# A two-layer graph network on one core: A + I in 256-column pieces, a round trip for x1, and output in whole batches

## The chip, the cores and the metric

One core of a Trainium2 chip runs the whole program. The metric is the device time of one execution in microseconds (us); the times below are a median of three runs and one execution that was profiled.

## What is computed

The input x holds 8 batches of 1024 rows with 128 features; adj is one 1024 x 1024 matrix for all batches. Cut to what matters:

```python
h  = relu(layernorm(x))
h  = relu(adj @ (h @ Wg0 + bg0));  h = relu(adj @ (h @ Wg1 + bg1))
for p in 1..4:                     # windows of p rows, an LSTM of p steps over each
    h[last row of each window] = lstm_last(Wih[p], Whh[p], windows of h)
x1 = x + h
f  = relu(layernorm(x1))
A_hat = dinv * (adj + I) * dinv    # dinv = rsqrt(column sums + row sums - diagonal)
hid = relu(batchnorm(A_hat @ f @ W1.T + b1))       # statistics over all 8 batches
out = x1 + batchnorm(hid @ W2.T + b2)              # statistics over all 8 batches
```

## The kernel before

Everything is written by hand for the five engines, with semaphores. TensorE (PE) multiplies in the reduced fp32 format and gets its accuracy from splitting each factor in a high and a low part: a product is hi x hi, hi x lo and lo x hi, accumulated in one PSUM bank. The adjacency matrix lies transposed in `adj_hi` and `adj_lo`, 8 tiles of 128 rows by 1024 columns each, and an aggregation runs over the 8 tiles `n` for each half `c` of 512 columns.

The program is a pipeline of periods (`periods`). In each, batch `front` does the two graph convolutions of the first network, the batch before it (`lstm`) goes through the 14 steps `k` of the LSTM (`STEPS`), the one before that (`ended`) gets its x1 (`residual`) and its second normalisation (`features`, giving `f_hi` and `f_lo`), and the one before that (`back`) does the aggregation of the second network (`normalised_hi`, `normalised_lo`), is scaled (`scaled_aggregate`) and gives its hidden layer (`hidden`). Periods 4 to 6 are a hardware loop, the others are written out. Period 8 has no `front`: there `back` is batch 5 and `late` is batch 6. Period 9 ends batch 6 and does batch 7 (`last_hi`, `last_lo`, `last_hidden`). On TensorE the order is fixed by `stage`: between step k and step k + 1 of the LSTM stands a fixed piece of the other batches' work.

The second network multiplies with adj + I. The kernel before keeps only adj and adds I as products of its own: `own_term` (L1097) follows the two 512-column products of `aggregate_hi` (L1092, L1093) for each of the four tiles whose diagonal block lies in this half, and precedes the one of `aggregate_lo` (L1107):

```python
pe.matmul(bank[:, i * P:(i + 1) * P], part[:, n, :], ident_r[:, :], start=False, stop=False)
```

So a batch has 8 such products with `f_hi` and 8 with `f_lo`, each of 128 columns and each with its own weight load.

x and later x1 of all 8 batches stay in `xa` (32 KB of each partition). The hidden layers of batches 0 to 3 are written to memory (`scratch`) as they come, and read back when the aggregations are done.

The start: SyncE (SP) issues the loads of adj, constants, weights and the first rows of adj, then waits for `blocks_masked`, which GpSimd (POOL) raises as it multiplies each 128 x 128 diagonal block with the identity (L460), since the buffers of adj are then free for x of batches 1 to 7. ScalarE (ACT) sums the rows (`sum_rows`) and writes the features of batch 0 (`last_features`).

The end: after batchnorm 1, TensorE makes 16 products of 512 columns with W2 (L1353) and VectorE (DVE) takes statistics of each (L1000) and keeps it in `z` (L1002). Then `batchnorm(1, ...)` makes scale and shift, with a power on POOL (L479) in the middle. The output runs in 16 half batches: ACT scales z (L635), TensorE transposes four blocks (L1052), DVE adds x1 (L1014) and SP stores 256 KB (L435), in hardware loops on all four.

## Time and profile before

| | |
|---|---|
| median of three runs | 697.39 us (696.31 to 698.31) |
| the profiled execution | 698.01 us |
| span of its trace | 695.9 us |
| PE busy | 660.1 us, 95% of the span, 3812 products |
| PE weight loads busy | 575.2 us, 83% |
| DVE busy | 501.4 us, 72% |
| ACT busy | 332.2 us, 48% |
| POOL busy | 40.7 us, 6% |
| memory read, written | 19.22 MB, 8.39 MB |

The span is what the trace covers; the 2.1 us between it and the execution's own time lie around it. Products overlap in the engine, and their ends are modelled. So what one costs in a stream is read from the starts of two that follow each other, and not from its duration.

### The profile page before, as it was taken

To read this page: it belongs to the slowest core of one execution; us is meant where nothing else is said; L and a number is where in the kernel's file an instruction comes from. 1 tells how busy PE (TensorE), PEld (TensorE's weight loads), DVE (VectorE), ACT (ScalarE), POOL (GpSimd) and SP (SyncE) were. 2 spreads that over 40 slices of the span, in tenths; PEclk is the share of its full clock that TensorE was granted. 3 is DMA by queue.
4 is the path that set the end of the run, shared out by engine and by line. 5 is a ranking of instruction groups with operands and counts; after the bars stand their busy time and mean duration, and the time that the engine had idled before them with its cause. 6 is when DMAs were issued, how large, how long until landed. Compare 5 with 4: busy or idle time off the path is not lost.

```text
span 695.9 us, 11744 instructions
## 1 busy us (share of the span) xinstructions
PE 660.1 (95%) x3812; PEld 575.2 (83%) x3812; DVE 501.4 (72%) x1353; ACT 332.2 (48%) x739; POOL 40.7 (6%) x53
## 2 busy tenths in 40 slices
PE   8698999989999999999999999999999999999976
PEld 7587788878898889889899899888988988888435
DVE  5577786778478767877677767866787477687675
ACT  5555445543444535454445445353545454531926
POOL 1111010011001100101001100110010001000000
PEclk9899999999999999999999999999999999999997
DMA  8860000000000100000000100010000000001506
GB/s 309 307 250 1 1 1 0 1 1 1 1 1 0 61 2 1 1 32 32 0 0 0 60 0 0 0 60 0 1 1 0 1 1 1 1 1 44 199 1 241
DMA packets 14426, 28.15 MB, mean 40 GB/s; under 512 B 2352, under 2 KB 3248, under 8 KB 14384
## 3 DMA queue, kind: packets, MB, share of 16 engines
q1 hardware_dynamic: 13952, 27.42, 10.7%
q8 instruction: 23, 0.38, 0.2%
q10 hardware_dynamic: 432, 0.20, 0.1%
q14 instruction: 19, 0.16, 0.1%
HBM read 19.22 MB, written 8.39 MB: 40 GB/s over the span
## 4 chain that ended last, share of the span: by engine, by line
PE 73%; DVE 12%; issue 7%; ACT 3%; POOL 0%; DVEq 0%; POOLq 0%; ACTq 0%
PE bank L1107 12%; PE bank L1022 11%; PE bank L1092 11%; PE bank L1093 11%; PE bank L1024 10%; PE bank L1023 10%; PE bank L1052 3%; PE bank L1085 2%; DVE rec L745 2%; ACT cell_tanh L520 2%; DVE state_hi L645 1%; DVE state_lo L647 1%; ACT gate L515 1%; PE bank L1101 1%; DVE cell L734 1%
## 5 line engine op out<-in xcount | busy, mean ns | idle before, releaser
L515 ACT ACTIVATE gate<-bank,bias 128x258 f32<-128x258 f32 (+1 forms) x392 | 171.1, 505 | 196.8 <-PE bank L1024 196.3
L1022 PE MATMUL bank<-state_hi,wih_hi 128*128 128x258 f32 (+1 forms) x392 | 121.2, 309 | 12.6 <-DVE state_lo L647 11.9
L1023 PE MATMUL bank<-state_lo,wih_hi 128*128 128x258 f32 (+1 forms) x392 | 117.7, 300 | 0.0
L1024 PE MATMUL bank<-state_hi,wih_lo 128*128 128x258 f32 (+1 forms) x392 | 117.5, 300 | 0.0
L1092 PE MATMUL bank<-adj_hi,y_hi 128*128 128x512 f32 x240 | 95.7, 399 | 0.0
L1093 PE MATMUL bank<-adj_lo,y_hi 128*128 128x512 f32 x240 | 95.3, 397 | 0.0
L1022 PEld LDWEIGHTS bank<-state_hi,wih_hi 128*128 128x128 f32 x392 | 73.8, 188 | 19.2 <-DVE state_lo L647 15.0
L745 DVE TENSOR_TENSOR rec<-gate,cell_tanh 128x258 f32<-128x258 f32 (+1 forms) x104 | 48.8, 470 | 54.4 <-ACT cell_tanh L520 54.4
L520 ACT ACTIVATE cell_tanh<-cell 128x258 f32<-128x258 f32 (+1 forms) x112 | 50.4, 450 | 72.4 <-DVE cell L734 51.0
L1023 PEld LDWEIGHTS bank<-state_lo,wih_hi 128*128 128x128 f32 x392 | 74.0, 189 | 2.6
L1024 PEld LDWEIGHTS bank<-state_hi,wih_lo 128*128 128x128 f32 x392 | 73.9, 189 | 0.0
L1022 PE MATMUL bank<-rec_hi,whh_hi 128*128 128x258 f32 (+1 forms) x224 | 66.0, 294 | 1.8 <-DVE rec_lo L647 1.7
L1024 PE MATMUL bank<-rec_hi,whh_lo 128*128 128x258 f32 (+1 forms) x224 | 65.6, 293 | 0.0
L1023 PE MATMUL bank<-rec_lo,whh_hi 128*128 128x258 f32 (+1 forms) x224 | 65.4, 292 | 0.0
L1107 PE MATMUL bank<-adj_hi,y_lo 128*128 128x512 f32 x240 | 61.3, 397 | 0.0
L729 DVE TENSOR_TENSOR cand<-gate 128x258 f32<-128x258 f32 (+1 forms) x56 | 25.3, 452 | 43.8 <-ACT gate L515 43.4
L1093 PEld LDWEIGHTS bank<-adj_lo,y_hi 128*128 128x128 f32 x240 | 45.5, 190 | 9.7
L1092 PEld LDWEIGHTS bank<-adj_hi,y_hi 128*128 128x128 f32 x240 | 45.5, 190 | 9.7
L1107 PEld LDWEIGHTS bank<-adj_hi,y_lo 128*128 128x128 f32 x240 | 43.9, 188 | 9.3 <-issue 0.5
L1092 PE MATMUL bank<-adj_hi,f_hi 128*128 128x512 f32 x112 | 46.7, 417 | 0.0
L1022 PEld LDWEIGHTS bank<-rec_hi,whh_hi 128*128 128x128 f32 x224 | 42.3, 189 | 2.8 <-DVE rec_lo L647 2.7
L1093 PE MATMUL bank<-adj_lo,f_hi 128*128 128x512 f32 x112 | 44.4, 396 | 0.0
(177 smaller groups left out, 1147.1 us busy)
## 6 DMA issues: line engine op xcount, KB each, us to landing
hidden_scratch<-hb SPq DMA_DIRECT2D x16, 256.0 KB, 2.0
hidden<-hidden_scratch SPq DMA_DIRECT2D x4, 1024.0 KB, 9.2
out_dram<-xa SPq DMA_DIRECT2D x16, 256.0 KB, 2.0
xa<-adj_t_dram SPq DMA_DIRECT2D x7, 512.0 KB, 9.0
xa<-x_dram SPq DMA_DIRECT2D x7, 512.0 KB, 8.6
rows_over_f<-adj_rows_dram SPq DMA_DIRECT2D x4, 512.0 KB, 7.4
gate<-adj_rows_dram SPq DMA_DIRECT2D x2, 512.0 KB, 6.9
xa<-x_dram SPq DMA_DIRECT2D x2, 256.0 KB, 3.3
```

Source lines behind the costliest of these rows:

```text
L515: act.activation(gate[:, q, st.own], gate_ps[q][:, 0:n], ACT.Tanh if q == CELL else ACT.Sigmoid, bias=bias[:, (st.p - 1) * GATES + q:(st.p ...
L520: act.activation(cell_tanh[:, st.own], cell[:, st.own], ACT.Tanh).then_inc(tanh_ready, 1)
L729: dve.tensor_tensor(cand[:, own], gate[:, IN, own], gate[:, CELL, own], ALU.mult).then_inc(cand_ready, 1)
L745: dve.tensor_tensor(rec[:, own], gate[:, OUT, own], cell_tanh[:, own], ALU.mult).then_inc(h_ready, 1)
L1022: pe.matmul(bank, a_hi, b_hi, start=first, stop=False)
L1023: pe.matmul(bank, a_hi, b_lo, start=False, stop=False)
L1024: return pe.matmul(bank, a_lo, b_hi, start=False, stop=last)
L1052: last = pe.transpose(banks[c][:, i * P:(i + 1) * P], tile(c * TPC + i), ident[:, :])
L1085: last = pe.matmul(small[c][:, i * P:(i + 1) * P], feat[:, n * P:(n + 1) * P], wg[:, which, :], start=True, stop=True)
L1092: pe.matmul(acc[c][:, :], hi[:, n, :], adj_hi[:, n, c * CH:(c + 1) * CH], start=n == 0, stop=False)
L1093: pe.matmul(acc[c][:, :], hi[:, n, :], adj_lo[:, n, c * CH:(c + 1) * CH], start=False, stop=False)
L1107: last = pe.matmul(bank[:, :], lo[:, n, :], adj_hi[:, n, c * CH:(c + 1) * CH], start=False, stop=n == NT - 1)
```

## The change

- `own_hi` and `own_lo` hold, for each tile n, the 256 columns of adj + I that contain the diagonal block. For an own tile each 512-column product becomes two of 256: one with the kept piece, one with the other 256 columns of the half. The products with the identity are gone.
- The pieces are made once: POOL adds I to each diagonal block before it masks it (8 operations more ahead of `blocks_masked`), ACT rounds the blocks (`own_rounded`), POOL subtracts (`own_rests`), and ACT copies the neighbouring blocks in period 1 (`own_rest`, 16 copies after steps 6, 7, 10 and 11). DVE waits for `own_ready` ahead of step 3 of period 1, since `own_blocks` lies over the recurrent buffers.
- To make room, `xa` holds five batches. x1 of batches 0 to 2 is stored to memory, x of batches 5 to 7 is loaded in its place, and x1 comes back behind the four loads of the hidden layers. `cand` is gone too: the LSTM's candidate is written over the cell gate.
- At the end, the last piece of z is kept after the statistics are handed to POOL, TensorE multiplies eight dummy blocks meanwhile (`stay_awake(2)`), and the output runs in ten pieces without loops: half batches for batches 0 and 7, whole ones of 1024 columns between, with two slots and two pairs of banks in turn.

The core of the diff:

```diff
@@ SP
-            for b in range(1, B):
+            for b in range(1, HELD):                       # HELD = 5
                 sp.dma_start(xa[:, b, :, :]..., x[b]...)
...
+            for j in range(2, SPILLED + 3):
+                out_b, hid_b = j - 2, j - 3
+                if out_b < B - HELD:
+                    sp.wait_ge(x1_ready, NC * (out_b + 1))
+                    sp.dma_start(x1_scratch[out_b], xa[:, out_b, :, :]...).then_inc(x1_stored, 16)
+                    sp.wait_ge(x1_stored, 16 * (out_b + 1))
+                    sp.wait_ge(f_scaled, out_b + 1)
+                    wait_past(sp, x_late_in, 16 * out_b)
+                    sp.dma_start(xa[:, out_b, :, :]..., x[HELD + out_b]...).then_inc(x_late_in, 16)
+                if hid_b >= 0:
...
+            for b in range(B - HELD):
+                sp.dma_start(x1_over_adj[:, b, :, :]..., x1_scratch[b]).then_inc(x1_back[b], 16)
-            with sp.Fori(0, B) as b:
-                for c in range(NC):
-                    sp.wait_ge(y_added, b * NC + c + 1)
+            for n, (b, chunks) in enumerate(out_pieces):
+                sp.wait_ge(y_added, n + 1)
...
@@ POOL
             for n in range(NT):
                 pool.wait_ge(adj_in[n], 16)
+                pool.tensor_tensor(own_blocks[:, n, :], adj_stage[n][:, n * P:(n + 1) * P], ident[:, :],
+                                   ALU.add).then_inc(own_step, 1)
                 pool.tensor_tensor(diag_blocks[:, n, :], ..., ALU.mult).then_inc(blocks_masked, 1)
+            def own_rests():
+                for i in range(2):
+                    pool.wait_ge(own_hi_set, i + 1)
+                    pool.tensor_tensor(on_diagonal(own_lo, i), blocks_of(i), on_diagonal(own_hi, i)..., ALU.subtract)
@@ ACT
                 sum_rows(range(5, NT))
+                own_rounded()
                 last_features(g, 1)
...
+                    if k in (6, 7, 10, 11) and front is not None and front.loop is None and front.base == 1:
+                        own_rest((6, 7, 10, 11).index(k))
@@ DVE
+                    if k == P2 and second:
+                        dve.wait_ge(own_ready, 2)
...
+                        if coming.base >= HELD:
+                            dve.wait_ge(x_late_in, coming.count(16, 16 * (1 - HELD)))
...
-                dve.tensor_scalar(piece, gate_ps[n % 4][:, :], bn2[:, 0, 0:1], None, ALU.add).then_inc(z_set, 1)
+                if n < B * NC - 1:
+                    keep_z(n)
-            batchnorm(1, zstats[:, :, :], bn2, 7, bn2_ready)
+            batchnorm(1, zstats[:, :, :], bn2, 7, bn2_ready, lambda: keep_z(B * NC - 1))
@@ PE
-            def own_term(bank, c, part, n):
-                if n // TPC == c:
-                    i = n % TPC
-                    pe.matmul(bank[:, i * P:(i + 1) * P], part[:, n, :], ident_r[:, :], start=False, stop=False)
+            def aggregate_own(bank, c, part, n, right, own, first=False, last=False):
+                if n // TPC != c:
+                    return aggregate(bank, c, part, n, right, first, last)
+                a = n % TPC * P // PAIR * PAIR                # PAIR = 256
+                z = PAIR - a
+                pe.matmul(bank[:, a:a + PAIR], part[:, n, :], own[:, n, :], start=first, stop=False)
+                return pe.matmul(bank[:, z:z + PAIR], part[:, n, :], right[:, n, c * CH + z:c * CH + z + PAIR],
+                                 start=False, stop=last)
...
+            def features_hi(bank, c, n):
+                aggregate_own(bank, c, f_hi, n, adj_hi, own_hi, first=n == 0)
+                aggregate_own(bank, c, f_hi, n, adj_lo, own_lo)
...
+            pe.wait_ge(z_set, B * NC - 3)
+            stay_awake(2)
+            for n, (b, chunks) in enumerate(out_pieces):
+                pe.wait_ge(y_set, n + 1)
+                wait_past(pe, y_added, n - 1)
```

TensorE, at the start of `normalised_hi` for half 0 in a period. Before, the tiles 0 to 3 take two products of 512 and one of 128 (two tiles shown):

```order
L1107 MATMUL bank<-adj_hi,y_lo 128x512 x8
L1092 MATMUL bank<-adj_hi,f_hi 128x512
L1093 MATMUL bank<-adj_lo,f_hi 128x512
L1101 MATMUL bank<-ident_r,f_hi 128x128
L1092 MATMUL bank<-adj_hi,f_hi 128x512
L1093 MATMUL bank<-adj_lo,f_hi 128x512
L1101 MATMUL bank<-ident_r,f_hi 128x128
```

The same place in the changed kernel:

```order
L1154 MATMUL bank<-adj_hi,y_lo 128x512 x8
L1163 MATMUL bank<-own_hi,f_hi 128x256
L1164 MATMUL bank<-adj_hi,f_hi 128x256
L1163 MATMUL bank<-own_lo,f_hi 128x256
L1164 MATMUL bank<-adj_lo,f_hi 128x256
L1163 MATMUL bank<-own_hi,f_hi 128x256
L1164 MATMUL bank<-adj_hi,f_hi 128x256
L1163 MATMUL bank<-own_lo,f_hi 128x256
L1164 MATMUL bank<-adj_lo,f_hi 128x256
```

An own tile goes from three instructions with 1152 columns to four with 1024; with `f_lo` it goes from two with 640 to two with 512. All the rest of TensorE's order in the periods stands where it stood.

VectorE, from the last two pieces of z to the output. Before:

```order
L1000 BN_STATS zstats<-bank 128x6
L1002 TENSOR_SCALAR z<-bank,bn_98 128x512
L979 BN_AGGR bnm<-zstats 128x2
L982 TENSOR_SCALAR bnv<-bnm 128x2
L987 SCALAR_TENSOR_TENSOR bnu<-bnm,bn_98,bnn 128x1
L991 TENSOR_TENSOR bns<-bnr,bn_98 128x1
```

In the changed kernel (`bnun` holds bnu and bnn):

```order
L1064 BN_STATS zstats<-bank 128x6
L1038 BN_AGGR bnm<-zstats 128x2
L1041 TENSOR_SCALAR bnv<-bnm 128x2
L1046 SCALAR_TENSOR_TENSOR bnun<-bnm,bn_100,bnun 128x1
L1060 TENSOR_SCALAR z<-bank,bn_100 128x512
L1051 TENSOR_TENSOR bns<-bnr,bn_100 128x1
L1053 SCALAR_TENSOR_TENSOR bnt<-bnr,bnun,bn_100 128x1
L1078 TENSOR_TENSOR x_over_adj<-bank,x_over_adj 128x512 x2
L1078 TENSOR_TENSOR x_over_adj<-bank,x_over_adj 128x1024 x2
L1078 TENSOR_TENSOR xa<-bank,xa 128x1024 x4
L1078 TENSOR_TENSOR xa<-bank,xa 128x512 x2
```

The last piece of z moved from ahead of the statistics' sum to behind it, into the wait for POOL, and the additions of the output stand in a row.

## Rows read from the trace of the kernel before

**Rows 1.** Windows: length, busy us (instructions) of each engine, PE clock, DMA share, GB/s.
```profile
120.00:600.00 480.00, 471.79 (x2834) 424.20 (x2832) 352.74 (x980) 226.89 (x542) 24.46 (x24) 1.00 0.03 9
643.00:652.00 9.00, 8.12 (x41) 5.18 (x40) 4.79 (x15) 7.63 (x11) 0.70 (x1) 1.00 1.03 389
...
674.90:678.70 3.80, 0.06 (x1) 0.00 (x0) 2.06 (x7) 0.81 (x2) 0.69 (x1) 0.91 0.00 0
678.80:684.80 6.00, 6.00 (x29) 6.00 (x30) 3.98 (x6) 6.00 (x9) 0.00 (x0) 0.50 0.40 155
684.90:691.50 6.60, 5.09 (x37) 3.68 (x35) 6.14 (x11) 4.52 (x7) 0.00 (x0) 1.00 0.82 318
```

**Rows 2.** Waits of PE between 180 and 556 us: total us, times, longest.
```profile
PE bank L1022 <- DVE unsplit L768: 0.4, 2, 0.2
```

**Rows 3.** Timeline of PE, tiles with f_hi (start, us, engine, line, operation).
```profile
255.92 0.45 PE L1092 MATMUL bank<-adj_hi,f_hi 128*128 128x512 f32 x1
...
256.44 0.22 PE L1101 MATMUL bank<-ident_r,f_hi 128*128 128x128 f32 x1
...
257.65 0.44 PE L1092 MATMUL bank<-adj_hi,f_hi 128*128 128x512 f32 x1
```

**Rows 4.** Timeline of PE, tiles with f_lo.
```profile
264.20 0.46 PE L1107 MATMUL bank<-adj_hi,f_lo 128*128 128x512 f32 x1
...
265.25 0.92 PE L1107 MATMUL bank<-adj_hi,f_lo 128*128 128x512 f32 x3
```

**Rows 5.** Timeline of PE, first and last of twelve products of 258 columns.
```profile
240.73 0.28 PE L1022 MATMUL bank<-rec_hi,whh_hi 128*128 128x258 f32 x1
...
242.04 0.28 PE L1024 MATMUL bank<-rec_hi,whh_lo 128*128 128x258 f32 x1
```

**Rows 6.** Timeline of PE in periods 8 and 9, what follows own tiles.
```profile
583.04 0.37 PE L1022 MATMUL bank<-state_hi,wih_hi 128*128 128x344 f32 x1
600.68 0.39 PE L1022 MATMUL bank<-state_hi,wih_hi 128*128 128x258 f32 x1 [0.68 <-DVE state_lo L647]
619.05 1.09 PE L1052 MATMUL bank<-ident,state 128*128 128x128 f32 x8
```

**Rows 7.** Timeline of DVE in periods 8 and 9, what those wait for.
```profile
582.32 0.43 DVE L647 TENSOR_TENSOR state_lo<-rec,state_hi 128x258 fp32r<-128x258 f32 x1
618.49 0.51 DVE L742 TENSOR_TENSOR state<-gate,cell_tanh 128x258 f32<-128x258 f32 x1 [0.49 <-ACT cell_tanh L520]
```

**Rows 8.** Timeline of all engines from the last piece of z to the output.
```profile
675.62 0.73 DVE L1002 TENSOR_SCALAR z<-bank,bn 128x512 f32<-128x512 f32 x1
...
677.56 0.16 DVE L991 TENSOR_TENSOR bns<-bnr,bn 128x1 f32<-128x1 f32 x1 [0.76 <-POOL bnr L479]
...
678.75 0.47 PE L1052 MATMUL bank<-ident,feat 128*128 128x128 f32 x1 [3.79 <-ACT feat L635]
```

**Rows 9.** Timeline of SP (its queue) and of DVE in the output.
```profile
680.92 12.88 SPq L435 DMA_DIRECT2D out_dram<-xa  x16
684.28 0.69 DVE L1014 TENSOR_TENSOR xa<-bank,xa 128x512 f32 x1 [0.16 <-PE bank L1052]
685.13 6.07 DVE L1014 TENSOR_TENSOR xa<-bank,xa 128x512 f32 x10 [0.15 <-PE bank L1052]
```

**Rows 10.** Groups by line and form, ACT from 640 us on: busy us, mean ns.
```profile
L628 ACT ACTIVATE hb<-hb,bnt,bns 128x1024 f32<-128x1024 f32 x2 | 2.4, 1224 | 0.0
```

**Rows 11.** Timeline of POOL, SP's queue, DVE and ACT in the first two periods.
```profile
24.73 2.95 POOL L460 TENSOR_TENSOR hb<-xa,ident 128x128 f32<-128x128 f32 x7 [15.65 <-DVE adj_lo L685]
28.11 0.40 SPq L415 DMA_DIRECT2D xa<-x_dram  x1
36.54 0.29 DVE L661 BATCH_NORM_STATS2 stats<-xa 128x6 f32<-128x128 f32 x1
46.67 0.66 ACT L545 ACTIVATE h<-bank 128x172 f32<-128x172 f32 x2 [1.75 <-PE bank L1107]
79.75 1.97 ACT L515 ACTIVATE gate<-bank,bias 128x344 f32<-128x344 f32 x4 [2.30 <-PE bank L1024]
```

More of the change, by code:

```diff
@@ L338, in program @@
         blocks_masked = sem("blocks_masked")
+        own_step, own_hi_set, own_ready, own_rest_set = (
+            sem("own_step"), sem("own_hi_set"), sem("own_ready"), sem("own_rest_set"))
+        x1_stored, x_late_in = sem("x1_stored"), sem("x_late_in")
+        x1_back = [sem(f"x1_back{b}") for b in range(B - HELD)]
         w_hi_ready, w_lo_ready = sem("w_hi_ready"), sem("w_lo_ready")
@@ L555, in last_features, with own_rounded, own_rest @@
                 ins.then_inc(h2_ready, 1)
+            def own_rounded():
+                act.wait_ge(own_step, NT)
+                for i in range(2):
+                    act.activation(on_diagonal(own_hi, i), blocks_of(i), ACT.Identity).then_inc(own_hi_set, 1)
+            def own_rest(q):
+                for own, half in ((own_hi, adj_hi), (own_lo, adj_lo)):
+                    for i in range(2):
+                        n, at = 2 * q + i, (1 - i) * P
+                        act.activation(own[:, n, at:at + P], half[:, n, q * PAIR + at:q * PAIR + at + P].bitcast(F32),
+                                       ACT.Identity).then_inc(own_rest_set, 1)
             def last_hidden_set(g):
@@ L630, in _ @@
             act.wait_ge(bn2_ready, 1)
-            def output(pair):
-                for n in range(OUT_SLOTS):
-                    wait_past(act, y_t, pair.count(OUT_SLOTS, n + 1 - OUT_SLOTS))
-                    act.activation(out_slot[n], z_pairs[:, pair.index, n * CH:(n + 1) * CH], ACT.Identity, scale=bns[:, 0:1],
-                                   bias=bnt[:, 0:1]).then_inc(y_set, 1)
-            output(Graph(0))
-            with act.Fori(0, B // 2 - 1) as i:
-                output(Graph(1, i))
+            for n, (b, chunks) in enumerate(out_pieces):
+                wait_past(act, y_t, n - 1)
+                width = len(chunks) * CH
+                act.activation(out_slot[n % 2][:, 0:width], z[:, b, chunks[0] * CH:chunks[0] * CH + width], ACT.Identity,
+                               scale=bns[:, 0:1], bias=bnt[:, 0:1]).then_inc(y_set, 1)
         @block.vector
@@ L1103, in aggregate_lo, with aggregate @@
-            def aggregate_lo(c, lo, tiles, bank, own=False):
-                for n in tiles:
-                    if own:
-                        own_term(bank, c, lo, n)
-                    last = pe.matmul(bank[:, :], lo[:, n, :], adj_hi[:, n, c * CH:(c + 1) * CH], start=False,
-                                     stop=n == NT - 1)
-                return last
+            def aggregate(bank, c, part, n, right, first=False, last=False):
+                return pe.matmul(bank[:, :], part[:, n, :], right[:, n, c * CH:(c + 1) * CH], start=first, stop=last)
@@ new lines, in aggregate_hi, with features_lo @@
+            def aggregate_hi(c, hi, tiles):
+                for n in tiles:
+                    aggregate(acc[c], c, hi, n, adj_hi, first=n == 0)
+                    aggregate(acc[c], c, hi, n, adj_lo)
+            def features_hi(bank, c, n):
+                aggregate_own(bank, c, f_hi, n, adj_hi, own_hi, first=n == 0)
+                aggregate_own(bank, c, f_hi, n, adj_lo, own_lo)
+            def features_lo(bank, c):
+                for n in ALL_TILES:
+                    last = aggregate_own(bank, c, f_lo, n, adj_hi, own_hi, last=n == NT - 1)
+                last.then_inc(agg_done, 1)
@@ L1175, in convolution_lo @@
                 pe.wait_ge(y_lo_set, g.count(2 * NC, which * NC + NC))
-                last = aggregate_lo(c, y_lo, tiles, acc[c])
+                for n in tiles:
+                    last = aggregate(acc[c], c, y_lo, n, adj_hi, last=n == NT - 1)
                 if NT - 1 in tiles:
@@ L1196, in normalised_hi @@
                     pe.wait_ge(f_hi_set, g.count(1, 1))
+                    if g.loop is None and g.base == 0:
+                        pe.wait_ge(own_ready, 2)
+                        pe.wait_ge(own_rest_set, 2 * NT)
                     wait_past(pe, h2_ready, at_most(g.count(NC, 2 * NC + c + 1), B * NC))
@@ L1201, in normalised_hi @@
                         pe.wait_ge(x1_ready, ended.count(NC, c + 1))
-                aggregate_hi(c, f_hi, tiles, own=True)
+                for n in tiles:
+                    features_hi(acc[c], c, n)
             def normalised_lo(g, c):
                 pe.wait_ge(f_lo_set, g.count(1, 1))
-                aggregate_lo(c, f_lo, ALL_TILES, acc[c], own=True).then_inc(agg_done, 1)
+                features_lo(acc[c], c)
             def hidden(g, n, front):
```

131 lines of the change are left out of this document (70 added, 61 removed).

## The prediction

> **What bounds the kernel now.** I read the windows by stage first. From 120 to 600 us TensorE is busy for 471.8 of 480 us, DVE for 353 and ACT for 227, and the DMA engines 3% of the time [rows 1]. A busy share of modelled products says little by itself, so I read who waits. Between 180 and 556 us, which are the periods 3 to 7 of 75.2 us each, TensorE waited 0.4 us in all [rows 2]. In these five periods its stream of instructions is the time, and every nanosecond taken out of it comes off the end, until another chain is late. In periods 8 and 9 fewer batches are in flight, and the waits are real [rows 6]. The end is another kernel: statistics, a power on POOL, then 16 half batches through ACT, PE, DVE and SP [rows 8, 9].
>
> **The products with I.** What a product costs is read from starts. Three tiles with `f_hi`, each two products of 512 and one of 128, take 257.65 - 255.92 = 1.73 us, so 0.577 us a tile [rows 3]. Three tiles with `f_lo` take 265.25 - 264.20 = 1.05 us, 0.350 us each [rows 4]. A product of 256 columns isn't in the trace, but one of 258 is: eleven starts in 1.31 us, 0.119 us each [rows 5]. Its operands and banks are of the same kind, so this is the value I take. Its lower bound is 256/258 of that, 0.118 us. Its upper bound is the mean of the two instructions of a `f_lo` tile, 0.350 / 2 = 0.175 us, where a long one stands beside one too short to cover a load [rows 4]. At 0.119 us, a `f_hi` tile costs 4 x 0.119 = 0.476 us (0.101 less) and a `f_lo` tile 2 x 0.119 = 0.238 us (0.112 less). With 8 of each, a batch saves 8 x 0.213 = 1.70 us: 0.40 for each half of `f_hi`, 0.45 for each half of `f_lo`. There is one more weight load a tile pair, but one fewer that only 128 columns cover, and those are the dear ones.
>
> What of it reaches the end:
> - Periods 3 to 7 (batches 0 to 4): all, 5 x 1.70 = 8.5 us. With the stream shorter, the recurrent chain (ACT, DVE, split) is the next to be late. No step loses more than 0.45 us of cover, and a chain that is late by less than that would already show as a wait now and then; there is next to none [rows 2]. I take no loss, and rival 3 prices one.
> - Batch 5, period 8: the first halves save 0.85. The second `f_hi` half is followed by step 7 at 583.04, whose `state_lo` ended at 582.32 + 0.43 = 582.75 [rows 6, 7]: 0.29 of 0.40 counts. Its `f_lo` half saves 0.45. Together 1.6 us.
> - Batch 6: the first half ends in a wait of 0.68 us for `state_lo`, which grows by what is saved [rows 6], so nothing; its `f_lo` half saves 0.45; the second half ends at the transposes of 619.05, whose state was ready at 618.49 + 0.51 = 619.00 [rows 6, 7]: 0.05. Its `f_lo` half lies ahead of the wait for batch 7's features: nothing. Together 0.5 us.
> - Batch 7: the first half is swallowed by the wait for the second four tiles; the rest is a chain of TensorE up to the last aggregate: 0.45 + 0.40 + 0.45 = 1.3 us.
>
> Sum: 8.5 + 1.6 + 0.5 + 1.3 = 11.9 us.
>
> The Trainium skill (TensorE: Matmul & The Clock Gate, Back-to-back issue gap) gives 134, 262 and 518 cycles for isolated products of 128, 256 and 512 columns at 2.4 GHz. By that a `f_hi` tile would go from 1170 to 1048 cycles and a `f_lo` tile from 652 to 524, together 0.10 us instead of 0.213, and the sum would have some 5.6 us here. The rows speak against it for the tile as it is now: 1170 cycles are 0.49 us, and it takes 0.577 [rows 3].
>
> **The making of the pieces.** POOL's 8 additions cost what its multiplications do, 2.95 / 7 = 0.42 us each [rows 11], so `blocks_masked` is complete 3.4 us later and SP's load of x of batch 1 goes from 28.11 to 31.5 us, with five loads of rows behind it. DVE reads x at 36.54, five us later; one load of 512 KB at 389 GB/s takes 1.35 us [rows 1, 11]. Hidden; without that cover up to 1.5 us. The two roundings on ACT, some 0.6 us each, lie in its wait of 1.75 us [rows 11]. The 16 copies in period 1 go in fours of some 1 us into waits of ACT of about 2 us, of which one is shown [rows 11]. DVE's wait for `own_ready` ahead of step 3 comes some 10 us after POOL could be done; behind it stand only the cells. I take zero, and 0 to 2 us for the range.
>
> **x1's round trip.** Three stores and three loads of 512 KB in periods 2 to 4, where the DMA engines are 3% busy [rows 1]. SP waits for `f_scaled` (step 7), and behind it stand the stores of the hidden layer, which come with step 9, so they aren't held up; DVE needs the new x two periods later. At the end three more loads (1.6 MB, 4 us) stand behind the four of the hidden layers, and 20 us ahead of their use. Zero. The candidate in the place of the gate changes no count.
>
> **The end.** The last z piece leaves the chain: 0.6 us less, since it fits in the 0.76 us wait for POOL [rows 8]. TensorE idles 3.79 us ahead of the output, and for the next 6 us it is granted 0.50 [rows 1, 8], the level of 1.2 GHz. With the dummy products the idle time is about 2 us, and I expect 2.4 GHz, so the first addition starts some 0.4 us earlier still, at about 679.0 on this clock. Then DVE adds two halves, and a whole batch every 1.2 us: twice 6.07 / 10, as long as the 1.22 us of an ACT instruction of 1024 columns [rows 9, 10]. It would be done at 689.8, against 685.13 + 6.07 = 691.2. SP is what ended last before: 16 stores took 12.88 us, 0.80 each, and the span ended 2.1 us after the last [rows 9]. Ten stores without a loop aren't late. But the data is: 3.67 MB wait for the first whole batch, done at about 682.5, and at the 389 GB/s of the hidden layers' loads [rows 1] they need 9.4 us, so they end at 691.9 and the span 1.5 us later, at 693.4. The whole end gives 2.5 us: at least 1.0, at most 3.6 where DVE is the limit and not the DMA.
>
> **The sum.** 698.01 - 11.9 - 2.5 = 683.6 us for a run like the profiled one. That stands 0.6 us above the median, well within the spread of the three runs; I take half of it off and forecast **683.3 us**.
>
> **The rivals.**
> 1. *The short product pays more.* Two pieces write one bank in turn, and their cost may be between 0.119 and 0.175 us. At 0.137 a batch saves 8 x (0.927 - 0.822) = 0.84 us, half: with the end 2.5 us, 698 - 5.9 - 2.5, about 689.5. For it: no product of 256 columns is in the trace. Against: 258 is as near as a row can be. 6%.
> 2. *The other side: the piece costs over 0.154 us*, the price at which six of them are the 0.927 us of a tile pair now. At 0.20 us it is 64 x (1.20 - 0.927) = 17.5 us more and 2.5 less at the end: 713 us. It would take a penalty for half a bank; nothing in the rows shows one. 2%.
> 3. *The recurrent chain takes the place.* A wait of 0.5 us at one or two steps of each of the five periods gives 3 us back: 686.5. For it: periods 8 and 9 have such waits. Against: 0.4 us of them in 376 us [rows 2]. 10%.
> 4. *The output stays cold.* TensorE is granted 1.2 GHz for the first 6 us as now, half batches come every 0.85 us, and the end gives 1.3 us instead of 2.5: 684.5. 14%. The Trainium skill (TensorE: Matmul & The Clock Gate, Part 4) says that transposes don't count as work for the clock; then it would never rise, and the end would give 0.7 us. The trace disagrees: it rose at 684.9 with nothing but transposes since 678.8 [rows 1].
> 5. *The start is late*, as x, rows or the roundings come on the path: 1.5 us, 684.8. 8%.
>
> The forecast has the other 60%. It, 4 and 5 lie between 681 and 686.5 with the bounds of their terms, 3 up to 687.5. Range 680.8 to 687.5. A difference of under 0.3%, 2.1 us, is no change to this measurement: faster 0.96, same 0.02, slower 0.02.
>
> **What would show it.** Right: the products L1163 and L1164 start 0.12 us apart; the period is 73.5 us long; PE's waits in periods 3 to 7 stay under 1 us; the wait at 600.68 grows to about 1.1 us; in the output the clock is 1.00, SP's stores aren't back to back and the DMA share is near 1. Wrong: a spacing over 0.13 us, waits of PE for `rec_lo` or `state_lo` in the periods, a start of period 1 that is later than now, or an output whose end stays 18 us behind the first ACT instruction.

## The result and the profile after

The changed kernel takes 684.91 us in the median of 4 runs (683.88 to 685.0), the kernel before 697.75 us in the 4 runs beside it: a ratio of 0.982, with a 95% interval of 0.9805 to 0.9831. Forecast were 683.3 us, in a range of 680.8 to 687.5. The profiled execution took 685.0 us, with a span of 683.2 us.

The windows by stage, of the changed kernel (length, busy us and instructions of PE, PEld, DVE, ACT and POOL, then PE clock, DMA share, GB/s):

```profile
120.00:600.00 480.00, 471.29 (x2956) 430.81 (x2955) 357.42 (x997) 232.14 (x553) 23.71 (x24) 1.00 0.04 16
...
662.00:665.70 3.70, 2.27 (x18) 1.84 (x16) 2.49 (x8) 0.81 (x2) 0.70 (x1) 1.00 0.00 0
665.80:671.50 5.70, 4.64 (x33) 3.52 (x34) 3.89 (x5) 5.51 (x6) 0.00 (x0) 1.00 0.33 124
671.50:680.70 9.20, 4.33 (x32) 3.26 (x31) 5.85 (x6) 3.85 (x4) 0.00 (x0) 0.98 1.03 377
680.80:682.40 1.60, 0.00 (x0) 0.00 (x0) 0.00 (x0) 0.00 (x0) 0.00 (x0) 0.50 0.06 24
```

The reader is to see three things against [rows 1]. TensorE is as busy as before in the periods, so it still bounds them. The first 5.7 us of the output run at the full clock, where before they had 0.50. And the last row is new: for 1.6 us every engine is idle and the DMA share is 0.06, which is one of 16 DMA engines.

The waits of PE from 180 to 548 us, of the changed kernel. This is the whole list, and answers to [rows 2]:

```profile
PE bank L1086 <- DVE unsplit L823: 0.3, 2, 0.2
```

The timeline of PE, of the changed kernel (columns as in [rows 3]): one pair of tiles with `f_hi`, then four of the waits in period 9 and behind it.

```profile
253.99 0.28 PE L1163 MATMUL bank<-own_hi,f_hi 128*128 128x256 f32 x1
254.11 0.28 PE L1164 MATMUL bank<-adj_hi,f_hi 128*128 128x256 f32 x1
254.23 0.28 PE L1163 MATMUL bank<-own_lo,f_hi 128*128 128x256 f32 x1
254.35 0.28 PE L1164 MATMUL bank<-adj_lo,f_hi 128*128 128x256 f32 x1
254.46 0.39 PE L1154 MATMUL bank<-adj_hi,f_hi 128*128 128x512 f32 x1
...
589.47 0.39 PE L1086 MATMUL bank<-state_hi,wih_hi 128*128 128x258 f32 x1 [1.01 <-DVE state_lo L702]
...
603.88 0.39 PE L1086 MATMUL bank<-rec_hi,whh_hi 128*128 128x258 f32 x1 [0.23 <-DVE rec_lo L702]
...
613.81 0.39 PE L1163 MATMUL bank<-own_hi,f_hi 128*128 128x256 f32 x1 [1.59 <-DVE f_hi L844]
...
618.18 0.50 PE L1154 MATMUL bank<-adj_hi,f_hi 128*128 128x512 f32 x1 [0.33 <-DVE f_hi L844]
```

Four pieces take 254.46 - 253.99 = 0.47 us: 0.118 us each, where the 258 columns took 0.119 [rows 5]. The wait at 589.47 is the one of 600.68 [rows 6]; it has grown from 0.68 to 1.01 us. The wait for `rec_lo` at 603.88 is new.

The timeline of all engines from the last piece of z on, of the changed kernel, against [rows 8, 9]:

```profile
663.72 0.74 DVE L1060 TENSOR_SCALAR z<-bank,bn 128x512 f32<-128x512 f32 x1
...
664.56 0.16 DVE L1051 TENSOR_TENSOR bns<-bnr,bn 128x1 f32<-128x1 f32 x1
...
665.75 0.66 PE L1435 MATMUL bank<-ident,feat 128*128 128x128 f32 x4 [1.48 <-ACT feat L693]
...
667.17 4.47 SPq L468 DMA_DIRECT2D out_dram<-x_over_adj  x4
...
672.60 6.07 SPq L468 DMA_DIRECT2D out_dram<-xa  x6
...
676.99 0.69 DVE L1078 TENSOR_TENSOR xa<-bank,xa 128x512 f32<-128x512 f32 x1 [0.21 <-PE bank L1435]
```

The piece of z now lies in the wait for POOL, and `bns` waits for nothing. The last store is issued at 677.7, but the last byte lands at 682.4.

A few milestones compare the profiles, each read from the first start of its group, in us of the trace. "Periods" is from the transposes of the second batch's x, where the pipeline begins, to the first product with W2. "W2 to output" ends with ACT's first instruction of the output, "output" with the span.

| us | begin | periods | W2 to output | output | span |
|---|---|---|---|---|---|
| before | 46.47 | 600.68 | 30.74 | 18.03 | 695.92 |
| changed | 45.45 | 589.22 | 30.22 | 18.31 | 683.20 |
| difference | -1.02 | -11.46 | -0.52 | +0.28 | -12.72 |

The forecast had 0, -11.9, -0.6 and -1.9. So the experiments ask two things: is the large term really the products, and what took the output's 1.9 us. An output that ends 18 us behind ACT's first instruction was also one of the prediction's own signs of being wrong, and it came: 18.31 us.

### The profile page after: what moved, and what is told of

Same layout as the page of the kernel before. It is cut to its first block, busy times and chain, and to the rows that moved or that the text cites. A ratio compares the mean times of both kernels' runs of the same rounds, so it can differ in the third digit from the quotient of the medians.

```text
span 683.2 us, 11732 instructions
## 1 busy us (share of the span) xinstructions
PE 646.2 (95%) x3892; PEld 570.1 (83%) x3892; DVE 499.8 (73%) x1346; ACT 336.3 (49%) x751; POOL 45.7 (7%) x63
## 4 chain that ended last, share of the span: by engine, by line
PE 69%; DVE 15%; issue 8%; ACT 4%; POOL 0%; POOLq 0%; DVEq 0%; ACTq 0%
PE bank L1154 28%; PE bank L1086 11%; PE bank L1088 10%; PE bank L1087 10%; PE bank L1164 3%; PE bank L1163 3%; DVE rec L800 2%; ACT cell_tanh L562 2%; PE bank L1149 2%; PE bank L1116 1%; DVE state_lo L702 1%; DVE state_hi L700 1%; DVE cell L789 1%; ACT gate L557 1%; DVE cell L786 1%
## 5 line engine op out<-in xcount | busy, mean ns | idle before, releaser
L784 DVE TENSOR_TENSOR gate<-gate 128x258 f32<-128x258 f32 (+1 forms) x56 | 25.3, 451 | 42.5 <-ACT gate L557 42.2
L1087 PEld LDWEIGHTS bank<-rec_lo,whh_hi 128*128 128x128 f32 x224 | 42.4, 189 | 0.0
L1088 PEld LDWEIGHTS bank<-rec_hi,whh_lo 128*128 128x128 f32 x224 | 42.2, 189 | 0.0
```

The costliest lines, as they stand in the source:

```text
L784: dve.tensor_tensor(gate[:, CELL, own], gate[:, IN, own], gate[:, CELL, own], ALU.mult).then_inc(cand_ready, 1)
L1087: pe.matmul(bank, a_hi, b_lo, start=False, stop=False)
L1088: return pe.matmul(bank, a_lo, b_hi, start=False, stop=last)
```

## The experiments

Each kernel ran beside the kernel before on the same chip, and its ratio is to that. The kernel before had 697.71 us in the first four experiments (18 runs), 697.4 in the next four (9), 697.53 in the last four (9).

**The products with I put back.** All else of the change is kept; the pieces are still made, bar one block, but not used.

```diff
-aggregate_own(bank, c, f_hi, n, adj_hi, own_hi, first=n == 0)
-aggregate_own(bank, c, f_hi, n, adj_lo, own_lo)
+aggregate(bank, c, f_hi, n, adj_hi, first=n == 0)
+aggregate(bank, c, f_hi, n, adj_lo)
+own_term(bank, c, f_hi, n)
...                                        # features_lo likewise
```

> The changed kernel with the products with the identity back on TensorE (the kept pieces are still made, all but one block, but not used). Theory A (a pair of own tiles with f_hi and f_lo costs 0.927 us so and 0.71 us in pieces, and nearly all of it reaches the end): 11.5 us slower than the changed kernel, 696.4 us, period 75.2 us. Rival B (the products are worth about half, and the rest of the 12.8 us came from room in memory, the order of loads or the new start): 690 to 691 us. The start of period 1 tells apart whether the 1.0 us won there is an effect of the edits at the start (then it stays) or of TensorE's clock.

Measured: 695.34 us (694.4 to 695.94), ratio 0.9968 [0.9955, 0.9981], which is 10.4 us more than the changed kernel, where 11.5 were expected. Three periods take 483.93 - 259.06 = 224.87 us here, and 476.27 - 256.32 = 219.95 in the changed kernel: 1.64 us each, where 1.70 were forecast. The products carry the gain. But the kernel before needs 485.16 - 259.56 = 225.60 us for the same three, so 0.24 us of each period comes from the rest of the change. From the transposes of period 3 to the first product with W2 it is 462.80 us before, 461.69 with the products put back and 451.50 in the second profile of the changed kernel (below): 10.2 us are the products, and 1.1 us are the rest. Products of 512 columns of the convolution start 0.2328 us apart in this kernel and 0.2327 in the changed one, 0.2339 before and 0.2337 in the next experiment. Why, I didn't find.

**The new end alone**, in the kernel before: whole batches in straight code, the piece of z moved, the 8 dummies; no pieces, no round trip of x1.

```diff
+out_pieces = [(b, chunks) for b in range(B) for chunks in ([[0], [1]] if b in (0, B - 1) else [[0, 1]])]
...
+batchnorm(1, zstats[:, :, :], bn2, 7, bn2_ready, lambda: keep_z(B * NC - 1))
...
+pe.wait_ge(z_set, B * NC - 3)
+stay_awake(2)
...
```

> The kernel before with only the new end: last z piece late, eight dummy products, ten output pieces in straight code. Theory A (the DMA engines limit the output once it runs in whole batches, so the new end is worth 0.2 us as between the two traces): within 0.5 us of the kernel before. Rival B (the new end is worth the 2.5 us that I forecast, and something in the changed kernel, such as the x1 loads or their place, takes it back): 2 to 2.5 us faster than the kernel before.

Measured: 695.88 us (694.64 to 697.56, 12 runs), ratio 0.9975 [0.9964, 0.9985], 1.8 us under the kernel before. In its profile, W2 to output is 30.22 us and the output 16.09, together 2.46 us less than before. That is the forecast 2.5: by this profile the term was right for this end by itself, and the 1.8 us between the medians, whose interval goes from 1.0 to 2.5 us, don't contradict it. In the changed kernel something takes it back.

**Half batches**, as the first of three on the output: 16 pieces of 256 KB with four slots, in the changed kernel.

```diff
-out_pieces = [(b, chunks) for b in range(B) for chunks in ([[0], [1]] if b in (0, B - 1) else [[0, 1]])]
+out_pieces = [(b, chunks) for b in range(B) for chunks in [[0], [1]]]
+out_slot = [feat[:, 0:CH], feat[:, CH:T], h2[:, 0:CH], h2[:, CH:T]]
+out_banks = acc + small
...
```

> The changed kernel with the output in 16 half batches, four slots, straight code. Theory A (what limits the output is that 3.67 MB wait for the first whole batch, and the DMA engines then run full): stores start without the pause of 2 us after the first two, data ends some 2 us earlier, 682.9 us. Rival B (VectorE's pace and SP's limit, as the design of whole batches supposes): 16 additions at 0.61 us are 0.4 us slower in all and 16 issues cost more, 685.3 us or more.

Measured: 684.06 us (683.9 to 684.3), ratio 0.9807 [0.9795, 0.982], where 682.9 were expected; its interval overlaps the changed kernel's. Its output took 17.03 us, 1.3 less than the changed kernel's. In the changed kernel no store moves data from 4.7 to 6.1 us behind ACT's first instruction, since the first whole batch isn't ready; in this one they run on. The last addition ends at 12.83 us, as in the changed kernel (12.80).

**The kept piece as two products of 128 columns.** Nothing else is changed: 24 more products a batch.

```diff
-pe.matmul(bank[:, a:a + PAIR], part[:, n, :], own[:, n, :], start=first, stop=False)
+pe.matmul(bank[:, a:a + P], part[:, n, :], own[:, n, 0:P], start=first, stop=False)
+pe.matmul(bank[:, a + P:a + PAIR], part[:, n, :], own[:, n, P:PAIR], start=False, stop=False)
```

> The changed kernel with each kept piece of 256 columns multiplied as two of 128 (192 products more, the same columns). Theory A (a product of 128 columns can't cover the next weight load and costs 0.11 us in a stream, as the product with the identity did): 0.10 us for each, up to 19 us more, some 17 reaching the end, about 702 us. Rival B (a product costs its columns and a few ns, 0.056 us for 128): 685 us, no change.

Measured: 704.79 us (703.85 to 705.01), ratio 1.01 [1.0085, 1.0115], 19.9 us over the changed kernel, where some 17 were expected. The timeline of PE in this kernel:

```profile
257.71 0.33 PE L1165 MATMUL bank<-adj_hi,f_hi 128*128 128x256 f32 x1
257.88 0.22 PE L1163 MATMUL bank<-own_lo,f_hi 128*128 128x128 f32 x1
257.94 0.28 PE L1164 MATMUL bank<-own_lo,f_hi 128*128 128x128 f32 x1
258.05 0.33 PE L1165 MATMUL bank<-adj_lo,f_hi 128*128 128x256 f32 x1
258.22 0.22 PE L1163 MATMUL bank<-own_hi,f_hi 128*128 128x128 f32 x1
```

From one 128 + 128 + 256 to the next it is 258.22 - 257.88 = 0.34 us, against 0.236 for two of 256: a product of 128 columns costs 0.106 us more, nearly as much as one of 256 (0.118). So a short product isn't paid by its columns, as the forecast supposed. That what it pays is its weight load fits, but no run here changes the weight load alone. The Trainium skill (TensorE: Matmul & The Clock Gate, Back-to-back issue gap) gives isolated products of 128 and 256 columns 134 and 262 cycles, from which I estimate 0.056 and 0.109 us at 2.4 GHz. The trace agrees for 256 within 0.01 us (0.118), and not for 128 in this stream (0.106).

**TensorE's code in the output.** The trace lists, as transfers of a queue named instruction, pieces of code of 16 KB, in the changed kernel one every 15 to 23 us over most of the span, and none from 320.5 to 486.2 us, where the hardware loop repeats. I take them for TensorE's, which the trace doesn't say. One fell into the output of the changed kernel, 13.4 us behind ACT's first instruction, and took 1.13 us; one fell into that of the half batches. The idea: one DMA engine of 16 serves it while the stores fill all of them, and ends last. The next two experiments remove the fetch. The first turns TensorE's part into a loop, with 59 instructions fewer:

```diff
+def turned(slot, tiles, done, free):       # the waits, `tiles` transposes, one increment
...
+turned(0, TPC, 1, -1)
+turned(1, TPC, 2, 0)
+with pe.Fori(0, B // 2 - 1) as i:
+    turned(0, NT, 2 * i + 3, 2 * i + 1)
+    turned(1, NT, 2 * i + 4, 2 * i + 2)
+turned(0, TPC, B + 1, B - 1)
+turned(1, TPC, B + 2, B)
```

> The changed kernel, with TensorE's part of the output written as a loop over the whole batches (3 turns of two batches) and otherwise the same: the same transposes in the same order, 59 instructions fewer in TensorE's stream, so that its last 16 KB piece of code should not be fetched while the results are stored. Theory F (that fetch of 1.1 us is served by one of the 16 DMA engines while the stores fill all of them, and that engine ends last): no 16 KB transfer after the first ACT instruction of the output, the last packet lands 16.0 to 16.3 us behind it instead of 17.5, and the time is 1.2 to 1.5 us under the changed kernel's 684.9, at 683.5. Rival G (the late engine is late for another reason, as the 4 KB rows of a whole batch dealt unevenly to the engines, or as the stores' place in memory): the last packet stays at 17.5 us, and the time at 684.9, within 0.3.

Measured: 684.57 us (684.35 to 686.15), ratio 0.9823 [0.9804, 0.9842]. The fetch is gone, and DMA engines work alone at the end for 0.1 us instead of 1.7. But the granted clock fell to 0.50 for 3.4 us from 3.3 us into the output, the last addition ended at 14.04 us instead of 12.80, and the output took 17.66 us. The time doesn't tell the theories apart; the trace shows the tail gone.

The second does the same to the half batches:

```diff
...
+for n in range(4):
+    turned(n, n + 1, n - 3)
+with pe.Fori(0, B // 2 - 1) as i:
+    for n in range(4):
+        turned(n, 4 * i + n + 5, 4 * i + n + 1)
```

> Half batches in the output (16 pieces, four slots, as in the experiment before, which gave 684.06) and TensorE's part of it as a loop of four pieces, so that its last piece of code is not fetched in the output. Theory F: the fetch of 0.93 us is gone, and with it 0.8 to 1.0 us: last packet 15.4 us behind the first ACT instruction instead of 16.3, time 683.1. Rival G: as the half batches with the fetch, 684.06, within 0.3. Beside the kernel of whole batches without the fetch it tells what halves are worth by themselves: F says at most 0.3 us less, since the first store goes out 1 us earlier but the adds end at the same 12.8 us.

Measured: 683.41 us (682.59 to 684.71), ratio 0.98 [0.978, 0.982]; in its profile, of an execution of 684.36 us, the output took 15.98 us with the clock down for 3.4 us of it too. The medians of halves and whole batches differ by 1.2 us, where I expected 0.3 at most, but their intervals overlap; the two outputs differ by 17.66 - 15.98 = 1.68 us. With the clock down in both, the last addition ends at 14.04 us with whole batches and at 12.91 with halves.

**Without the dummies:**

```diff
-pe.wait_ge(z_set, B * NC - 3)
-stay_awake(2)
```

> The changed kernel without the 8 products that TensorE does between the last product with W2 and the first transpose (nothing of the result depends on them). The prediction's step (the granted clock falls before the output when TensorE idles there, and the dummies keep it at 2.4 GHz): the clock is granted 0.5 for some microseconds of the output, the first batches' transposes take 0.2 instead of 0.11 us each, and since the whole stage is then bound for a while by the transposes, it costs 0.4 to 1.3 us: 685.3 to 686.2. Rival H (the stores bound the end, so that slow transposes at its start are hidden): the clock falls and the time stays at 684.9, within 0.3. By theory F there is a second effect: 12 instructions fewer in TensorE's stream may move the 16 KB fetch past the last store, which would give back up to 1.4 us; the trace tells whether the fetch is there.

Measured: 686.08 us (684.55 to 686.94), ratio 0.9839 [0.9819, 0.9859]. TensorE waits 3.27 us ahead of the first transpose, and the clock falls. The window is of this kernel, in the output:

```profile
667.20:670.60 3.40, 2.96 (x16) 2.56 (x15) 1.48 (x3) 2.47 (x3) 0.00 (x0) 0.51 0.42 157
```

The output took 17.62 us. But in the kernel with the loop the clock fell in the same way with the dummies in place, and its output took 17.66. So the dummies don't guarantee the clock. The profiled executions took 684.74 and 684.57 us, so the 1.5 us between the two medians isn't in the profiles. Whether they raise the odds stays open.

**The last piece of z where it was:**

```diff
-if n < B * NC - 1:
-    keep_z(n)
+keep_z(n)
```

> The changed kernel with the last piece of z added right behind its statistics, as in the kernel before, and not while the root is computed. The prediction's term: the chain from the last product with W2 to the first ACT instruction of the output is longer by the piece's own time, 0.5 to 0.6 us (30.7 instead of 30.2 us from the first product with W2), and nothing hides it: 685.4. Rival: the wait for the root ends last in any case, 684.9 within 0.2.

Measured: 687.0 us (686.25 to 687.53), ratio 0.9852 [0.9831, 0.9873]. The timeline of this kernel:

```profile
664.99 0.73 DVE L1060 TENSOR_SCALAR z<-bank,bn 128x512 f32<-128x512 f32 x1
...
666.94 0.16 DVE L1051 TENSOR_TENSOR bns<-bnr,bn 128x1 f32<-128x1 f32 x1 [0.76 <-POOL bnr L521]
```

The wait of 0.76 us for POOL is back [rows 8], and W2 to output is 30.74 us, as before: the piece is worth 0.52 us, forecast 0.6. Of the 2.1 us over the changed kernel's median that leaves 1.6 which the edit's own chain doesn't explain; its profile shows the clock down twice more than the changed kernel's, at 153.8 us and in the output.

This kernel's instructions on TensorE are the changed kernel's, one for one, and its trace has no fetch in the output. So where the fetch falls isn't set by the code alone. That called for the changed kernel once more.

**The changed kernel again**, unedited:

> The changed kernel once more, beside the next ones. In nine profiles so far, the 16 KB fetch of TensorE's code fell into the output in two (this kernel's first profile and the half batches), and in both one DMA engine worked on alone for 1.1 to 1.6 us after the other 15 were done; the granted clock fell to 1.2 GHz for 3.4 us in the output of four others. The kernel with z early has this kernel's instructions on TensorE, and had no such fetch. If the fetch goes by the code (theory F1), it is here again at 13.4 us behind the first ACT instruction, and the last packet at 17.5. If it goes by time or chip (F2), it may be absent: then, by theory F, the last packet lands at 16.0 us where the clock stays up, and at 16.9 us where it falls. Time: 684.9 with the fetch, 683.5 without it and with the clock up, 684.4 without it and with the clock down.

Measured: 684.9 us (684.39 to 685.64), ratio 0.9822 [0.9809, 0.9836]. The median is the same, and the profile is the clearest comparison of the study. The transfers of the first profile of the changed kernel, from 677 to 683 us in 40 slices:

```profile
GB/s 355 341 369 382 396 396 328 396 464 396 328 396 341 382 355 314 369 410 396 341 369 410 396 355 246 27 27 27 27 14 27 27 27 27 27 14 0 0 0 0
...
q8 instruction: 1, 0.02, 1.2%
```

and of the second, from 678 to 684.5 us:

```profile
GB/s 353 403 403 391 378 391 365 391 391 378 365 378 391 403 391 403 341 378 391 365 303 0 0 0 0 0 0 0 0 0 0 0 0 0 101 0 0 0 0 0
...
q8 instruction: 1, 0.02, 0.9%
```

In the first the fetch (at 678.3) lies among the stores, and 27 GB/s, one engine's packets of 2 KB one after the other, run on for 1.6 us. In the second the stores end at once, and the fetch follows 2.2 us later. Their additions end at the same 12.80 us, 15 of 16 engines are done at the same 15.85 us, and the outputs took 18.31 and 16.71 us.

Counted packet by packet, the two profiles had started 1522 and 1519 stores of 2 KB by 13.0 us, and 1971 and 1989 by 15.5 us. So 18 packets of some 0.085 us each fell behind from the time of the fetch on, and these 18 run alone at the end. The expected 683.5 us didn't come all the same: this profiled execution took 684.39 us, as the periods took 590.20 us, 1.0 more than in the first profile. 0.7 of that came at one place, where the granted clock fell for 3.4 us at 153.6 us.

The same reading for all kernels of the study (fetch, last addition, end of the last time with half the DMA engines at work, last store packet, all in us behind ACT's first instruction):

```
                      fetch        last add   many till   last packet   alone
changed               13.4         12.80      15.85       17.51         1.66
changed again         (18.1)       12.80      15.85       15.95         0.10
products put back     none         12.80      15.85       15.96         0.11
new end alone         none         12.80      15.20       15.30         0.10
half batches          10.5         12.83      15.05       16.28         1.23
split in 128          (19.4)       13.94      16.75       16.86         0.11
loop, no fetch        none         14.04      16.80       16.91         0.11
halves, no fetch      none         12.91      15.10       15.21         0.11
no dummies            none         13.71      16.70       16.87         0.17
z early               none         13.75      16.70       16.86         0.16
halves, more dummies  none         12.91      14.50       14.72         0.22
x1 twice              none         14.14      16.95       17.07         0.12
more POOL code        13.0         13.91      16.90       18.46         1.56
before                none         13.31      17.15       17.24         0.09
```

A tail of more than 0.3 us stands in three rows, and these are the three with a fetch of 0.93 to 1.27 us among the stores. The Trainium skill (DMA: Bandwidth & Descriptors, Queues, rings and completion order) says that each DMA engine takes turns between the queues it has work for, a packet at a time. By that the engine that serves the fetch should fall behind with its stores and end late, and the trace agrees. In size there is a remainder: the engine was alone for 1.66, 1.23 and 1.56 us, while the fetches took 1.13, 0.93 and 1.27 us. Where the other 0.3 to 0.5 us come from is open.

**Halves with more dummies**: 12 instead of 8 ahead of the output, and one behind each of the first four halves.

```diff
-stay_awake(2)
+stay_awake(3)
...
+for n in range(4):
+    turned(n, n + 1, n - 3)
+    pe.matmul(gate_ps[0][:, 0:P], ones[:, :], ones[:, :], start=True, stop=True)
...
```

> The half batches without the last fetch (683.41 us, with the clock at 1.2 GHz for 3.4 us of its output, last add at 12.9 us, end 15.98 us behind the first ACT instruction) with more idle products: 12 instead of 8 ahead of the first transpose, and one behind each of the first four half batches. If the clock falls in the output because TensorE idles ahead of it and between the first half batches (theory H1), it stays at 2.4 GHz, and the end comes some 0.1 to 0.5 us earlier, since halves are hardly bound by the transposes: 683.0 to 683.3. If where it falls is not decided by these few idle microseconds (H2), it falls again, and the time stays at 683.4, within 0.3, or is 0.2 longer, as the products stand in the transposes' way.

Measured: 684.27 us (683.52 to 684.67), ratio 0.9812 [0.9798, 0.9825]. That is in neither expected range and 0.9 us over the halves without the new dummies, with intervals that overlap. The clock held, as these windows of the output show, first of the halves without the new dummies, then with them:

```profile
668.80:672.20 3.40, 3.38 (x16) 3.38 (x17) 2.59 (x4) 3.40 (x5) 0.00 (x0) 0.51 0.62 230
```

```profile
667.00:670.40 3.40, 3.26 (x27) 3.13 (x28) 2.53 (x4) 3.40 (x6) 0.00 (x0) 1.00 0.29 109
```

Its output took 15.45 us, the shortest of all; but its pipeline began at 46.81 us, 1.7 us later than that of the changed kernel beside it, and the median is 0.6 us under that one, with ratios whose intervals overlap. One profile with the clock up doesn't show that the dummies did it.

**x1 stored twice and read back twice:**

```diff
+for _again in range(2):
     sp.dma_start(x1_scratch[out_b], xa[:, out_b, :, :].rearrange("p n d -> p (n d)")).then_inc(x1_stored, 16)
...                                        # a wait behind each, and the read back likewise
```

> The changed kernel with every x1 of batches 0 to 2 stored twice to memory and read back twice, one transfer behind the other. The prediction's step (the round trip costs nothing: DMA is idle nine tenths of the periods, and the read back lands some 20 us before its first use): 684.9, within 0.3, and no new wait on DVE or TensorE. Rival (SP's queue or the scratch writes stand ahead of something, as the late load of x): x for batches 5 to 7 comes a few microseconds later, DVE's statistics wait for it, and the time is over by 0.5 us or more.

Measured: 686.19 us (685.8 to 687.47), ratio 0.9844 [0.9829, 0.986], 1.3 us over the changed kernel beside it. No wait of PE is new from 180 to 548 us: the list has the same row of 0.3 us, two times. Against the second profile of the changed kernel the pipeline begins 0.5 us later and the output is 1.1 us longer with the clock down in it; the periods differ by 0.26 us. So the transfers lengthen no wait that I can find, while the expected "within 0.3" failed. Whether more transfers make such falls of the clock likelier is open.

**More code on GpSimd in the output**, 324 instructions that wait for what is there already:

```diff
+for n in range(B):
+    pool.wait_ge(y_set, n + 3)
+    for _ in range(40):
+        pool.wait_ge(y_set, n + 3)
+        pool.wait_ge(z_set, B * NC)
```

> The changed kernel with 324 more instructions on GpSimd alone, in eight portions between the pieces of the output: all are waits that are met already, nothing waits for them, and they only make its code be fetched while the stores fill the DMA. Theory F (code that is fetched in the full output is served by one DMA engine, which then ends last): two or three more fetches behind the first ACT instruction, one engine works alone at the end for about the fetches' time, 1 us each if all fall to the same engine, and the last packet lands 17.0 to 19 us behind instead of 16.0 to 16.9; time 685.5 to 687. Rival G (the fetches are spread, or small beside 4 MB): the last packet and the time stay as in the run of the changed kernel beside it, within 0.3.

Measured: 706.04 us (704.34 to 707.29), ratio 1.0118 [1.0102, 1.0134]. As a test it failed. The instructions took so long that the program ended some 19 us behind the stores, and no second fetch fell among the stores. What it has to say is its row in the table: a fetch of 16 KB at 13.0 us, and an engine alone for 1.56 us.

## Why the prediction was right, and where its sum was off

The mechanism was the forecast one, and the time came out 1.6 us over it. Its steps, of which some missed and one was helped by luck:

- **The price of a 256-column product** (0.119 us): 0.118 measured. Rivals 1 and 2, which had it dearer, are out. A period takes 73.3 us (forecast 73.5).
- **A batch saves 1.70 us**: 1.64 by the experiment that puts the products back. Up to the start of period 7, 4 x 1.70 + 0.40 = 7.2 us were forecast and 485.16 - 476.27 - 1.02 = 7.9 us came, 0.24 us a period of it from something else than the products. That part was luck: nothing in the prediction has it. Without the 1.1 us that it makes in all, the large term of 11.9 us would have come out at some 10.4 in place of 11.46.
- **No new wait in periods 3 to 7**: 0.3 us, as before. Rival 3 is out.
- **The last batches** gave 3.6 us from period 7 on, where the other 4.7 were forecast. This is the step of the large term that failed, and the waits show where. First, the forecast has batch 5 save 0.85 us with its first halves, but TensorE already waited for `state_lo` behind them in the kernel before, and the wait grew by 0.38 us. Before, then changed:

```profile
570.84 0.39 PE L1022 MATMUL bank<-state_hi,wih_hi 128*128 128x258 f32 x1 [1.55 <-DVE state_lo L647]
```

```profile
560.03 0.39 PE L1086 MATMUL bank<-state_hi,wih_hi 128*128 128x258 f32 x1 [1.93 <-DVE state_lo L702]
```

  Second, batch 6 had saved 0.45 us with its first `f_lo` half when TensorE came to the new wait for `rec_lo` at 603.88, and the shift between the two traces went from 11.66 back to 11.18 us. Both are rival 3's chain, in periods 8 and 9, where I hadn't counted every wait. Third, the granted clock fell at 560.8 us in this profile and not before: the shift went from 11.19 to 10.81 us at the wait above and to 9.46 in the fall, and most of the fall's 1.35 us came back by the wait of 589.47. In the second profile, without that fall, this part took 0.25 us less. Together the three are 1.1 us. The waits for `f_hi` of batch 7 (613.81, 618.18) took what was forecast, and behind them came the forecast 1.3 us.
- **The start costs nothing**: it was 1.0 us shorter, and no run shows that this is the change's doing. It began at 45.95 us in the new end alone, which has none of the edits at the start, and between 44.91 and 46.81 us in the twelve profiles of kernels that make the pieces, the changed kernel's two at 45.45 and 45.13, and the granted clock was low in each for 3.4 or 6.8 us between 27 and 37 us. The forecast took one profile's start as fixed.
- **The round trip costs nothing**: no wait of TensorE from 180 to 548 us shows it, and doubling it made none; why that kernel took 1.3 us more stays open beyond the later start and the clock in its output.
- **The end gives 2.5 us**: this step failed in size. In the profile of the new end alone it gave 2.46 us. In the changed kernel it gave 0.52 - 0.28 = 0.24 us. The table above says where it went: 1.6 us to the DMA engine that served the fetch, and 0.65 us because the stores moved 377 to 379 GB/s instead of the 407 of the new end alone. Within that sum, the first whole batch's store went out 5.24 us behind ACT's first instruction (forecast 5.2), its first packet 0.9 us later, which I hadn't counted, and the data took 9.7 us up to the end of 15 of the 16 engines (forecast 9.4). From the last packet to the end of the span it was 0.8 us, where I had put 1.5, so these two misses nearly cancel. The additions were done at 12.80 us (12.56). So the pacing by data was right, and what the forecast left out is that one engine can end behind the others.
- **The clock in the output** was 1.00 until the last addition in both profiles of the changed kernel, the level of 2.4 GHz. So rival 4 (684.5 us) and rival 5, the late start (684.8 us), came nearest in number, and neither was the cause. In seven of the other kernels it fell early in the output, in six of them with dummies ahead, and in the six with whole batches the bulk of the stores then ended 0.85 to 1.1 us later. The Trainium skill (TensorE: Matmul & The Clock Gate, Part 4) says that transposes don't count as work for the clock; the trace disagrees, with 10 us of output at 1.00 and nothing on TensorE but transposes, behind the dummies.

## What to carry to other kernels

In this stream a product of 128 columns costs about what one of 256 does (0.106 and 0.118 us), so cut work into pieces that are long enough, even if it means keeping a sum twice; read the price from starts in a stream. Before a saving is counted, look for every wait that stands behind it on the same engine, as a wait that is already there swallows it. Where a stage is bound by data, look at how long each DMA engine works and not only at GB/s: one transfer of another queue among the stores, here 16 KB of code, can make one engine last. And before a difference of 1 us between two kernels is explained, profile one of them twice.

## What the runs showed of the hardware

- Code of an engine is a transfer like others: 16 KB took 0.93 to 1.27 us on one DMA engine among stores, and one engine then ended 1.2 to 1.7 us behind the other 15. The same program had it 13.4 and 18.1 us into its output in two executions.
- Stores of the same 3.67 MB ran at 407 GB/s in the kernel with the new end alone and at 377 to 379 GB/s in those with the moved x1. Why is open.
- Between 60 us and the output, the granted clock fell at two places only, each time for 3.4 us, and not in every execution. One lies 0.4 to 1.2 us behind the end of a wait of TensorE of 1.75 us in period 2 (the fall at 153.6 us and its like), in 5 of the 14 profiles. The other lies 0.5 to 1.7 us behind the end of the wait for `state_lo` in period 8 (560.8 us and its like): it fell in 7 of the 10 profiles where this wait is 1.93 us and in 1 of the 4 where it is 1.55. Whether the longer wait makes the fall likelier is open. The fall at 560.8 us cost 1.35 us at once, of which later waits took back all but 0.25; the one at 153.6 us cost 0.7.
